# A two-layer graph network: order of the last iteration, the queue of the result stores, and the steps of the first convolution's rows

### What is the reference?

```python
h = relu(layernorm(x))
# layer 0, messages along edges
msg = relu(concat(h[src], edge_attr) @ W_msg + b_msg)
mean_msg = segment_sum(msg, dst) / max(counts, 1)
u = layernorm(concat(h, mean_msg) @ W_upd + b_upd) * gamma + beta
x = x + relu(u + h)
# layer 1, two graph convolutions, self loops added to the edges
h = relu(layernorm(x))
def conv(h, W, b):
    dinv = rsqrt(degree)
    return segment_sum((h @ W)[src] * dinv[src] * dinv[dst], dst) + b
x = x + conv(relu(conv(h, W1, b1)), W2, b2)
```

### What was edited?

In the last iteration the window pairs are drawn as 2, 2, 1, 1, 1, 1, 0, 0 over the eight groups instead of one in each; TensorE and ScalarE follow one group behind, so that the two products and the copy that stood behind the iteration are gone. The stores are issued by ScalarE, between its copies. The root of the degree is kept for all tiles (`root_deg`); the bias is multiplied by it once, and `relu(row * dinv + b) * dinv` becomes `relu(row + b * root) * dinv^2`. The third part of a split is written by the subtraction itself, without a cast behind it.

```diff
@@ the order of the window pairs
+        def pairs_at(k, n):
+            return [n] if k < NT - 1 else [[0, 1], [2, 3], [4], [5], [6], [7], [], []][n]
+        def pairs_before(k, n):
+            if n == 0:
+                return [(k - 1, PAIRS - 1)] if k else []
+            return [(k, p) for p in pairs_at(k, n - 1)]
@@ VectorE, emit
-                        one_hots(k, q, 2 * n)
+                        windows = [2 * p + u for p in pairs_at(k, n) for u in range(2)]
+                        for w in windows[0::2] if len(windows) < 4 else windows[0:2]:
+                            one_hots(k, q, w)
                         between(k, q, i, n, 1)
                         if after(k, q, i, n):
                             edge_hots(*after(k, q, i, n))
                         between(k, q, i, n, 2)
-                        one_hots(k, q, 2 * n + 1)
+                        for w in windows[1::2] if len(windows) < 4 else windows[2:4]:
+                            one_hots(k, q, w)
@@ ScalarE, emit
-                        if n >= 1:
-                            copy_pair(k, q, i, n - 1)
-                        elif not is_first(k, 1):
-                            copy_pair(k - 1, 1 - q, i, PAIRS - 1)
+                        for b, p in pairs_before(k, n):
+                            copy_pair(b, b % 2, b // 2, p)
...
-                copy_pair(NT - 1, 0, NT // 2, PAIRS - 1)
@@ TensorE, emit
+                        for b, p in pairs_before(k, n):
+                            half(b, 2 * p)
+                            half(b, 2 * p + 1)
                         if n > 0:
-                            half(k, 2 * n - 2)
-                            half(k, 2 * n - 1)
...
-                half(NT - 1, WINDOWS - 2)
-                half(NT - 1, WINDOWS - 1)
                 end_updates()
@@ the stores: out of GpSimd's queue, into ScalarE's loop over the steps
                     act.copy(row_T[:, s % 2, :], turn_bank[0:WIDE + 1, s % 2 * P:s % 2 * P + P]).then_inc(rows_copied, 1)
+                    act.wait_ge(out_ready, s + 1)
+                    whole = tiles if first + tiles < NT else tiles - 1
+                    act.dma_start(out[first * P:(first + whole) * P, :].rearrange("(t p) f -> p t f", p=P),
+                                  x_sb[:, first:first + whole, :]).then_inc(out_stored, 16)
+                act.dma_start(out[FULL * P:N, :], x_sb[0:TAIL, FULL, :]).then_inc(out_stored, 16)
+                act.wait_ge(out_stored, 16 * (len(STEPS) + 1))
@@ split_z, steps 4 and 5 in one
-                        dve.tensor_tensor(z_rest[:, :], z_rest[:, :], to[1], ALU.subtract).then_inc(z_steps, 1)
-                    if step == 5:
-                        dve.tensor_copy(to[2], z_rest[:, :]).then_inc(z_split, 1)
+                        dve.tensor_tensor(to[2], z_rest[:, :], to[1], ALU.subtract).then_inc(z_split, 1)
@@ end_updates
-                    row_step(dve.tensor_tensor(conv[:, known, :], conv[:, known, :], wide(dinv[:, known], HID), ALU.mult))
-                    row_step(dve.tensor_tensor(conv[:, known, :], conv[:, known, :], over(b1_sb[:, :], NT - 2), ALU.add))
+                    row_step(dve.tensor_tensor(bias, over(b1_sb[:, :], NT), wide(root_deg[:, :], HID), ALU.mult))
+                    row_step(dve.tensor_tensor(conv[:, known, :], conv[:, known, :], bias[:, known, :], ALU.add))
+                    row_step(dve.tensor_tensor(dinv_2[:, :], dinv[:, :], dinv[:, :], ALU.mult))
...
-                    row_step(dve.tensor_tensor(z_rest_late[:, :, :], z_rest_late[:, :, :], to[1], ALU.subtract))
-                    dve.tensor_copy(to[2], z_rest_late[:, :, :]).then_inc(z_split, 2)
+                    dve.tensor_tensor(to[2], z_rest_late[:, :, :], to[1], ALU.subtract).then_inc(z_split, 2)
                     row_step(dve.tensor_tensor(conv[:, nodes, :], conv[:, nodes, :], z, ALU.add))
-                    row_step(dve.tensor_tensor(conv[:, nodes, :], conv[:, nodes, :], wide(dinv[:, nodes], HID), ALU.mult))
-                    row_step(dve.tensor_tensor(conv[:, nodes, :], conv[:, nodes, :], over(b1_sb[:, :], 2), ALU.add))
+                    row_step(dve.tensor_tensor(conv[:, nodes, :], conv[:, nodes, :], bias[:, nodes, :], ALU.add))
@@ first_rows
-                    row_step(dve.tensor_tensor(row, row, wide(dinv[:, nodes], HID), ALU.mult))
                     row_step(dve.tensor_tensor(row, row, conv[:, nodes, :], ALU.add))
-                    row_step(dve.scalar_tensor_tensor(z, row, 0.0, wide(dinv[:, nodes], HID), ALU.max, ALU.mult))
+                    row_step(dve.scalar_tensor_tensor(z, row, 0.0, wide(dinv_2[:, nodes], HID), ALU.max, ALU.mult))
...
-                    row_step(dve.tensor_tensor(row, row, to[:, :, 1, :], ALU.subtract))
-                    row_step(dve.tensor_copy(to[:, :, 2, :], row))
+                    row_step(dve.tensor_tensor(to[:, :, 2, :], row, to[:, :, 1, :], ALU.subtract))
```

More of the change, by code:

```diff
@@ L123, in gnn_kernel @@
         inside_span = sb("inside_span", [P, TILES])
+        root_deg, dinv_2 = base_i[:, :].bitcast(F32), firsts_f[:, :, 0]
         covered = sb("covered", [P, NT])
@@ L536, in _ @@
                 over_iterations(pool, emit)
[L537 to L543, removed]
             @block.vector
@@ L757, in degree @@
                         dve.wait_ge(deg_act, m + 1)
-                        dve.reciprocal(dinv[:, bass.ds(m, 1)], ud[:, 3:4]).then_inc(deg_dve, 1)
+                        dve.reciprocal(dinv[:, m:m + 1], root_deg[:, m:m + 1]).then_inc(deg_dve, 1)
                 def update(k, n, j):
@@ L814, in split_z @@
                     m = k - 3
-                    step = {(2, 0): 1, (2, 1): 2, (2, 2): 3, (3, 1): 4, (3, 2): 5}.get((n, j))
+                    step = {(2, 0): 1, (2, 1): 2, (2, 2): 3, (3, 1): 4}.get((n, j))
                     if not step or not has_end(k):
@@ L822, in split_z @@
                     if step > 1:
-                        dve.wait_ge(*step_of(z_steps, 4, m, step - 1))
+                        dve.wait_ge(*step_of(z_steps, 3, m, step - 1))
                     if step == 1:
@@ L933, in end_updates @@
                     dve.wait_ge(deg_act, NT)
-                    dve.reciprocal(dinv[:, NT - 1:NT], late[:, 3:4]).then_inc(late_dve, 1)
+                    dve.reciprocal(dinv[:, NT - 1:NT], root_deg[:, NT - 1:NT]).then_inc(late_dve, 1)
                     for t in pair:
@@ L963, in end_updates @@
                                              ALU.mult).then_inc(late_dve, 1)
-                    for n, j in ((2, 1), (2, 2), (3, 1), (3, 2)):
+                    for n, j in ((2, 1), (2, 2), (3, 1)):
                         split_z(NT, n, j)
@@ L969, in end_updates @@
                     row_step(dve.memset(row_sb[:, :, WIDE:WIDE + 1], 1.0))
+                    bias = parts[1][:, :, :].rearrange("p t c -> p (t c)").bitcast(F32)[:, 0:NT * HID]\
+                        .rearrange("p (t f) -> p t f", f=HID)
                     known = slice(0, NT - 2)
@@ L1120, in degree @@
                         act.wait_ge(*step_of(deg_dve, DEG_DVE, m, 2))
-                        act.activation(ud[:, 3:4], ud[:, 2:3], ACT.Sqrt).then_inc(deg_act, 1)
+                        act.activation(root_deg[:, m:m + 1], ud[:, 2:3], ACT.Sqrt).then_inc(deg_act, 1)
                 def update(k, n):
@@ L1168, in _ @@
                 act.wait_ge(late_dve, 2)
-                act.activation(late[:, 3:4], late[:, 2:3], ACT.Sqrt).then_inc(deg_act, 1)
+                act.activation(root_deg[:, NT - 1:NT], late[:, 2:3], ACT.Sqrt).then_inc(deg_act, 1)
                 act.wait_ge(late_dve, 9)
@@ L1317, in emit @@
                         elif not is_first(k, 1):
-                            half(k - 1, WINDOWS - 2)
-                            half(k - 1, WINDOWS - 1)
                             scatter(k - 1, NG - 1)
```

### What does the profiler show before the change?

The page is one execution under the profiler, slowest core; times in us unless marked ns, Lnnn a source line. Parts: engine busy times, 40 slices in busy tenths (PEclk is TensorE's granted clock), DMA queues, the critical chain, the costliest instruction groups (busy, mean ns, idle before and its releaser), DMA issues.

```text
span 2216.3 us, 53529 instructions
## 1 busy us (share of the span) xinstructions
PE 1870.1 (84%) x16237; PEld 1423.8 (64%) x16237; DVE 1477.6 (67%) x7387; ACT 1021.7 (46%) x2333; POOL 1542.1 (70%) x1588
## 2 busy tenths in 40 slices
PE   4599888888988888898988989888988888889776
PEld 3277666666666666666766666666666666666665
DVE  6587767666666766766776776766776767766621
ACT  5065544544544554554554545544544545544200
POOL 1777777777777777777777777777777777777001
PEclk9799999999998999999999999998999999999988
DMA  7345444444445445445445445445446446445993
GB/s 194 100 141 142 124 132 133 120 129 138 126 123 144 132 117 158 122 133 147 126 134 147 132 127 158 127 135 160 121 137 167 118 137 171 122 131 155 341 372 112
DMA packets 277666, 326.03 MB, mean 147 GB/s; under 512 B 157831, under 2 KB 214216, under 8 KB 277249
## 3 DMA queue, kind: packets, MB, share of 16 engines
q1 hardware_dynamic: 225018, 216.33, 32.4%
q0 software_dynamic: 51024, 105.73, 17.6%
q10 hardware_dynamic: 1332, 0.48, 0.1%
HBM read 275.83 MB, written 46.54 MB: 145 GB/s over the span
## 4 chain that ended last, share of the span: by engine, by line
POOL 62%; issue 21%; PE 8%; DMA 4%; DVE 2%; SPq 1%; POOLq 0%; ACT 0%; DVEq 0%; ACTq 0%
POOL work L529 62%; DMA work<-y_table,src_rows 3%; PE cell_banks L1417 2%; PE bank L1240 2%; DMA fields<-spare 1%; PE bank L1417 1%; PE cell_banks L1249 1%; PE bank L1450 1%; PE bank L1232 1%; PE bank L1262 1%; SPq L395 0%; POOLq L527 0%; PE bank L1353 0%; SPq L397 0%; DVE col_sums L997 0%
## 5 line engine op out<-in xcount | busy, mean ns | idle before, releaser
L529 POOL DMA_INDIRECT work<-y_table,src_rows x1563 | 1524.5, 975 | 524.4 <-issue 469.2
L1240 PE MATMUL bank<-work,wu_cat 128*128 128x512 f32 (+1 forms) x782 | 466.7, 681 | 236.3 <-DMA work<-y_table,src_rows 233.2
L706 DVE TENSOR_SCALAR cell_hot<-cell_key,cell_of 128x392 bf16<-128x392 f16 x2352 | 646.8, 328 | 19.4 <-PE cell_banks L1249 12.9
L1110 ACT ACTIVATE cells<-cell_banks 128x784 fp8e4<-128x784 f32 x392 | 323.1, 824 | 602.2 <-PE cell_banks L1249 602.2
L1232 PEld LDWEIGHTS bank<-wm_bot,work 128*128 128x128 f32 x3126 | 449.6, 207 | 207.4 <-issue 207.4
L1249 PE MATMUL cell_banks<-cell_hot,low_hot 128*128 128x392 bf16 x2352 | 481.9, 343 | 22.8 <-DVE low_hot L709 22.8
L709 DVE TENSOR_SCALAR low_hot<-iota_b,keys 128x128 bf16<-128x128 bf16 x2352 | 481.7, 274 | 0.0
L1232 PE MATMUL bank<-wm_bot,work 128*128 128x128 f32 x3126 | 449.7, 291 | 0.0
L1096 ACT ACTIVATE msgs<-bank 128x512 f32<-128x512 f32 x391 | 233.7, 598 | 445.2 <-PE bank L1240 443.2
L1262 PEld LDWEIGHTS bank<-hot,msgs 128*128 128x128 f32 x3126 | 408.3, 194 | 30.8 <-issue 5.8
L1262 PE MATMUL bank<-hot,msgs 128*128 128x48 f32 x3126 | 390.3, 268 | 1.4 <-DVE aggT L720 1.4
(11 more groups left out here) (244 smaller groups left out, 1186.6 us busy)
## 6 DMA issues: line engine op xcount, KB each, us to landing
work<-in_edges_T SPq DMA_DIRECT2D x195, 512.0 KB
adjacency<-cells SPq DMA_DIRECT2D x47, 784.0 KB
work<-y_table,src_rows POOLq DMA_INDIRECT x1563
keys<-fields SPq DMA_DIRECT2D x784, 4.5 KB
work<-adjacency SPq DMA_DIRECT2D x15, 784.0 KB, 9.9
aggT<-adjacency SPq DMA_DIRECT2D x9, 784.0 KB, 9.5
spare<-adjacency SPq DMA_DIRECT2D x9, 784.0 KB, 10.0
hT<-adjacency SPq DMA_DIRECT2D x8, 784.0 KB, 8.9
```

The lines of the kernel that those rows point to most:

```text
L529: pool.indirect_dma_start(gathered[n][:, t, :], None, y_table[:, :], bass.IndirectOffsetOnAxis(ap=src_rows[:, q, n * GT + t:n * GT + t + 1 ...
L706: dve.tensor_scalar(cell_hot[:, w % HB, t, :], cell_key[:, :], cell_of[:, q, w, t:t + 1], None, ALU.is_equal)
L1110: act.activation(cells[:, q, :, 2 * p:2 * p + 2, :].rearrange("p a w d -> p w a d"), pair.rearrange("p w (a d) -> p w a d", d=SUB), ACT.Co ...
L1240: pe.matmul(pm[n % 2][:, 0:c * D], ident, gathered[n][:, 0:c, :].rearrange("p t f -> p (t f)"), start=False, stop=True).then_inc(joined, 1)
```

### How long did it take before?

| what | value |
|---|---|
| median of three runs | 2210.41 us |
| the profiled execution, its own time | 2217.97 us |
| its span | 2216.3 us |
| PE (TensorE) busy | 1870.1 us, 84% |
| POOL (GpSimd) busy | 1542.1 us, 70% |
| DVE (VectorE) busy | 1477.6 us, 67% |
| ACT (ScalarE) busy | 1021.7 us, 46% |
| share of POOL, and of "issue", in the chain that ended last | 62%, 21% |
| L706 DVE, a window's cell columns, one of three | 328 ns |
| L709 DVE, a window's low columns, one of three | 274 ns |

### Faster or slower?

Change in run time: -0.4%.

| | before | after |
|---|---|---|
| median | 2211.44 us, 7 runs (2205.35 to 2214.33) | 2201.07 us, 7 runs (2199.62 to 2205.40) |
| ratio to before | 1 | 0.996, 95% interval 0.9948 to 0.9972 |
| profiled execution: time, span | 2217.97, 2216.3 us | 2204.87, 2203.2 us |

A forecast was written before the change was run, and what follows sets the result against it. Gathers set the pace until the last lands; behind it one chain runs to the end, VectorE pacing the first rows. Gains of 2.5 + 3.15 + 0.2 + 0.15 make 6.0 us: 2204.4 us, range 2200 to 2210.

The forecast's parts named there:

- What sets the order around the change: Behind the last gather's landing at 2061.90: one chain to the row sums, so time saved ahead of them reaches the end whole.
- Drawing the last iteration's cell columns ahead: Last iteration, landing to tally product (13.2 us): only the edges stay behind the last gather; gain 2.5 us, not the full 5.
- The cost that the forecast feared: First two groups of the last iteration: four windows each on VectorE hold TensorE up by some 2 to 3 us.
- Seven steps for nine: First-convolution rows, where VectorE sets the pace: degree product and last cast go, 0.63 us a batch, 3.15 us in five.
- A split in four steps instead of five: Late split: loses a cast of 0.25 us, perhaps hidden; counted as 0.15 us in the sum.
- The stores: End of the kernel: ScalarE should need less than GpSimd, but its last copy waits for the store ahead; net gain 0.2 us.
- the 6.0 us: Whole kernel: the sum of all forecast gains, leading to 2204.4 us.

### Why the forecast held in sum and not in its steps

The measured gain is 8.8 us of 2210 (ratio 0.996, 0.9948 to 0.9972). Its main cause is that GpSimd no longer leaves the block last. In the kernel before, GpSimd waited for the last store to land and only then ran the drain with which it leaves the block, 6.69 us in which every other engine stood. With the stores put back into GpSimd's queue alone, the drain of 6.69 us came back and 7.3 us of the gain went (ratio 0.9993). With only the stores moved, the kernel before gained 4.6 us (0.9979). That it is the late leaving and not the queue is shown by a kernel in which ScalarE stored and GpSimd merely waited as well: its drain took 5.54 us and the stretch behind VectorE's last sum 13.7 us, against 8.3, and the ratio rose to 0.9986. The other part of the gain is the shorter chain of VectorE's steps in the first convolution's rows: with these put back alone the kernel took 4.2 us longer. By their intervals these differences are uncertain by 2 to 4 us each.

- **What sets the order around the change.** Forecast: the gathers are untouched, and what is saved behind them reaches the end. That held in the traces: from the start of the last gather to the end of the span the profiled executions took 160.4 us before and 150.8 after, 9.6 us less, of which 6.8 lie behind the last sum. The remaining difference of the two spans, 3.5 us, is in when the last gather started, which varied by 13.5 us among eight traces in no order of the kernels. The landing of the last gather was not always what the last join (TensorE's products that bring in the gathered rows) waited for: the join stood 0.80 us for it before and not at all after.
- **Drawing the last iteration's cell columns ahead.** In the kernel before, two products of window columns stood behind the last iteration, ahead of the late products (TensorE's first products for the updates of the last two node tiles); drawn ahead, in earlier groups, they are gone from there. Forecast: 2.5 us, after VectorE has held TensorE up by 2 to 3 us in the two groups that draw twice the columns. This step failed, in a cost that it left out. With the columns drawn one pair in each group again, and nothing else changed, the ratio was 0.9961 against 0.996; the intervals of the two would still admit 2.5 us, but the traces show none from the last join to the first convolution's rows (27.9 to 30.1 us without the columns ahead, 28.9 to 31.1 with them). The cost that the forecast feared did not come: TensorE waited at most 0.43 us for a column in the doubled groups. The two products at the end did hold the late ones, as forecast, and without them the first late product starts about 2 us sooner behind the last join (5.9 to 6.7 us against 8.1 to 8.7). What was left out is TensorE's clock. The last scatter hangs on ScalarE, which copies a pair before its root in either order, and starts 5.1 us after the last join in both. Without window products to do in that time, TensorE waited 2.41 to 2.42 us at a stretch, with them 1.42 us. Then the four late products ran at a granted clock of 0.50, that is 1.2 GHz, in 4.5 us, where with the pairs put back they ran at 1.00, 2.4 GHz, in 2.4 us. In four of the five traces with the columns ahead the granted clock there was 0.50 throughout, in the fifth 0.59. The kernel before had 0.78 there and took 3.1 us. That the wait caused the fall is read from the order of events in eight traces; no run changed the wait alone. On the clock, the Trainium skill ("TensorE: Matmul & The Clock Gate", Part 1) says that an idle TensorE falls back to 1.2 GHz; the traces agree, with the wait just ahead of the fall.
- **Seven steps for nine.** Forecast: 0.63 us in each of five batches, 3.15 us, since VectorE sets their pace. The mechanism and the step were right: batches lay 3.43 us apart before and 2.80 after. With the nine steps put back alone the kernel took 4.2 us longer (0.9979). But a part is lost in the traces, where TensorE stops for 0.6 to 2.6 us with nothing that releases it; the stretch of the five batches shrank by 2.9 us in the changed kernel's trace, and by 1.1 to 2.8 in four others.
- **A split in four steps instead of five, for each tile.** Forecast: 0.15 us. It was not run apart, and it is too small for the traces to tell.
- **The stores.** Forecast: 0.2 us, a shorter issue less the wait of ScalarE's last copy. This is the term that was mis-sized: it is about 6 us. The loss was seen rightly (0.7 us between VectorE's last reduction and its last sum). The gain was looked for in issue and landing. The issue did end sooner, but the landing was still seen 3.0 us after the last sum, so nothing came of it. The 13.4 us between GpSimd's last issue and the end of the span were taken for a constant, and half of them was the drain.

The Trainium skill ("DMA: Bandwidth & Descriptors", Issuing engines are not separate DMA queues) says that DMAs started by different engines run on the same 16 DMA engines, and that starting them on several engines at once saves only issue time. For the transfer the traces agree (3.0 us either way). For the end of the kernel they do not: moving the stores and their wait took 6.7 us off it, since the wait decides which engine is the last to leave the block.

So the 6.0 us came near by luck: a term of 2.5 us shows no gain, and another of 0.2 us is about 6. What stays open is why TensorE stops in the batches without a release, and whether the columns would pay if ScalarE took its root before the last pair's copy, so that TensorE waited less; that was not tried.

### What carries over to other kernels?

The engine that waits for the last landing leaves the block last, and its drain is then paid in full (here 6.69 us on GpSimd, 8 ns on ScalarE): give that wait to an engine that leaves at once, and let GpSimd run out of work early, so that its drain is hidden. Read the stretch between the last store and the end of the span by asking the trace for the block's own line, before calling it constant. And where products are taken out of a chain, follow the next wait in the same engine's order: work that filled a wait gives nothing when it goes, and here TensorE's granted clock was at the lower level behind the longer wait, which took back what the missing products had given.

### What did the runs show of the hardware?

- GpSimd's drain at the end of the block took 6.69 us right behind a landing of its own stores (twice), 5.54 us when its last gather lay 144 us back, and 7.32 us when it began while its last stores were being issued. The same instruction took 8 ns on ScalarE behind its wait, 0.46 us on VectorE and 0.75 us on TensorE's queue. Begun on GpSimd while gathers were outstanding, in the changed kernel, it lasted 22.4 us, until 7.2 us after the last gather instruction had ended.
- A store took 0.31 to 0.42 us to issue on ScalarE and 0.57 to 0.82 us on GpSimd. The last two were seen as landed 3.0 us after VectorE's last sum, whichever engine issued them.
- The late products behind a wait of 1.42 us (and two of 0.2 to 0.5 us) ran at a granted clock of 1.00 in one trace and of 0.78 and 0.77 in two others; behind waits of 2.41 to 2.42 us it fell to 0.50 in all five traces, in one of them only within the first products.
